# Order of ScalarE's work inside a step: both exponentials and the row of maxima ahead of the scaling and copying of expert weights

**Profile.** The page is one execution under the profiler, slowest core; times in us unless marked ns, Lnnn a source line. Parts: engine busy times, 40 slices in busy tenths (PEclk is TensorE's granted clock), DMA queues, the critical chain, the costliest instruction groups (busy, mean ns, idle before and its releaser), DMA issues.

```text
span 3360.1 us, 54861 instructions
## 1 busy us (share of the span) xinstructions
PE 2239.4 (67%) x17262; PEld 1505.0 (45%) x17262; DVE 1732.0 (52%) x3701; ACT 1423.3 (42%) x2741; POOL 1117.5 (33%) x1220
## 2 busy tenths in 40 slices
PE   4876558557657666676565695799776777777710
PEld 2443334334333333343233584699654555655510
DVE  4765446446546455564453353355454555554544
ACT  1544335334433333443233463577544444554410
POOL 0021341242133034313413203000455555555567
PEclk7988788778778778877787797899877877888855
DMA  4454444435434543434452564766666666666643
GB/s 126 136 154 128 143 130 141 134 109 158 132 114 148 180 151 123 130 117 142 147 175 95 168 204 139 251 218 220 197 197 191 198 196 202 205 202 203 193 128 112
DMA packets 320530, 540.96 MB, mean 161 GB/s; under 512 B 45744, under 2 KB 166864, under 8 KB 318672
## 3 DMA queue, kind: packets, MB, share of 16 engines
q1 hardware_dynamic: 240960, 357.81, 34.0%
q0 software_dynamic: 53760, 151.06, 14.3%
q10 hardware_dynamic: 25536, 28.58, 2.6%
HBM read 292.71 MB, written 269.75 MB: 167 GB/s over the span
## 4 chain that ended last, share of the span: by engine, by line
PE 43%; issue 15%; DVE 14%; another core or an unknown queue 13%; ACT 6%; DMA 3%; SPq 3%; POOL 2%; ACTq 1%; DVEq 0%; POOLq 0%
PE ps L936 5%; PE ps L917 4%; PE ps L919 4%; PE ps L918 4%; PE ps L863 4%; PE ps L829 3%; DVE mn L1391 3%; ACT pT L1063 2%; PE ps L979 2%; PE ps L804 2%; PE ps L978 2%; PE ps L977 2%; PE ps L851 2%; PE ps L876 2%
## 5 line engine op out<-in xcount | busy, mean ns | idle before, releaser
L1063 ACT ACTIVATE pT<-ps 128x1024 f16<-128x1024 f16 (+4 forms) x1376 | 780.4, 586 | 924.1 <-PE ps L853 417.3
L693 POOL DMA_INDIRECT ks<-y_sorted,idx x512 | 509.1, 994 | 480.9 <-DMA y_sorted<-work 290.4
L679 POOL DMA_INDIRECT x_sorted<-xhl,idx x512 | 510.7, 997 | 373.3 <-DVE idx L1446 222.2
L1391 DVE TENSOR_REDUCE mn<-ps 128x1 f32<-128x512 f32 (+3 forms) x704 | 424.3, 634 | 233.9 <-PE ps L831 163.1
L829 PE MATMUL ps<-ks,qs 96*128 96x512 bf16 (+3 forms) x1024 | 327.1, 352 | 316.7 <-DVE gu_lo L1324 142.0
L917 PE MATMUL ps<-pT,gu_hi 128*128 128x256 f16 x1408 | 414.3, 294 | 72.3 <-issue 50.7
L918 PE MATMUL ps<-pT,gu_hi 128*128 128x256 f16 x1408 | 413.3, 294 | 35.1 <-issue 34.6
L919 PE MATMUL ps<-pT,gu_lo 128*128 128x256 f16 x1408 | 413.2, 293 | 29.5 <-issue 29.1
L936 PE MATMUL ps<-identh,qs 128*128 128x128 f16 x2816 | 256.8, 232 | 108.5 <-issue 80.6
L851 PE MATMUL ps<-qs,ks 99*128 99x512 bf16 (+3 forms) x1024 | 322.8, 336 | 0.0
L663 POOL TENSOR_SCALAR tiny<-mv 128x4 f32<-128x4 f32 x16 | 3.0, 188 | 950.9 <-DVE mv L1528 950.9
(11 more groups left out here) (172 smaller groups left out, 3677.1 us busy)
## 6 DMA issues: line engine op xcount, KB each, us to landing
qs<-x_sorted SPq DMA_DIRECT2D x352, 256.0 KB
y_sorted<-work SPq DMA_DIRECT2D x352, 256.0 KB
x_sorted<-zeros_h SPq DMA_DIRECT2D x99, 256.0 KB
qk_parts<-pbuf SPq DMA_DIRECT2D x64, 384.0 KB, 3.1
qs<-qk_parts SPq DMA_DIRECT2D x64, 384.0 KB
ks<-qk_parts SPq DMA_DIRECT2D x64, 384.0 KB
qk_parts<-pbuf SPq DMA_DIRECT2D x64, 256.0 KB, 3.1
attention<-yev ACTq DMA_DIRECT2D x64, 256.0 KB
```

The costliest lines, as they stand in the source:

```text
L679: pool.indirect_dma_start(xsort[g][:, :], bass.IndirectOffsetOnAxis(ap=at, axis=0), xhl[:, t, :], None).then_inc(s_scat, 16)
L693: pool.indirect_dma_start(yg[:, n % NYG, :].bitcast(I32), None, ysort[g][:, :], bass.IndirectOffsetOnAxis(ap=at, axis=0)).then_inc(s_yg[n ...
L1063: return nc.scalar.activation(o, i, f, **k)
L1391: V.tensor_reduce(mn[:, tt, h0:h0 + nh], ps[:, odd_bank("max", at, m), 0:nh * n].rearrange("p (a n) -> p a n", a=nh), axis=AX.X, op=ALU.ma ...
```

**Timings so far.**

| | before |
|---|---|
| median of three runs | 3354.12 us (3349.6 to 3355.78) |
| the profiled execution, its own time | 3361.89 us |
| its span | 3360.1 us |
| PE busy | 2239.4 us (67%) |
| DVE busy | 1732.0 us (52%) |
| ACT busy | 1423.3 us (42%) |
| POOL busy | 1117.5 us (33%) |
| granted TensorE clock, mean | 0.806 |

**Reference program.**

```python
att = jnp.einsum('bhtd,bhsd->bhts', q, k) * scale
att = jnp.where(causal, att, jnp.float32(-jnp.inf))
att = jax.nn.softmax(att, axis=-1)
y = jnp.einsum('bhts,bhsd->bhtd', att, v)
...
x = _layernorm(x + attention(x))
logits = x @ gate_w.T
top_w, top_idx = jax.lax.top_k(softmax(logits), 8)
...
gu = x @ guw.T              # every expert: guw 256 x 256, dw 256 x 128
g, u = jnp.split(gu, 2, axis=-1)
y = u * jax.nn.silu(g) @ dw.T
acc = acc + y * w_e[:, None]
x = _layernorm(x + acc)
```

**Change tried.** In the attention stage, ScalarE's list of a step is put in another order. Before: first exponential, scaling of the expert's rows, the copies of the expert's weights, second exponential, the copy of the transposed input, the other jobs, the row of maxima. After: first exponential, second exponential, row of maxima, copy of the transposed input, scaling of the expert's rows, copies of the expert's weights, the other jobs. No instruction is added or removed, and the lists of the other engines stay as they are.

```diff
                     exp(i, g, k, 0)
+                    exp(i, g, k, 1)
+                    if k == TURN[0] and max_group(i, e) is not None:
+                        max_out(max_group(i, e))
+                    if e in SLOT_X and nxt:
+                        x_out(i + 1, SLOT_X.index(e))
                     if prep_step(i, e):
                         scale_rows(*prep_step(i, e))
                     if e > 0 and prep_step(i, e - 1):
                         prepare(*prep_step(i, e - 1))
-                    exp(i, g, k, 1)
-                    if e in SLOT_X and nxt:
-                        x_out(i + 1, SLOT_X.index(e))
                     if e in SLOT_X1 and end:
                         x1_out(i - 1, SLOT_X1.index(e))
                     if e in SLOT_V and nxt:
                         values(i + 1, SLOT_V.index(e))
                     for n in range(2):
                         if e in SLOT_PARTS[n][1:3] and nxt:
                             part_copy(i + 1, n, SLOT_PARTS[n][1:3].index(e))
-                    if k == TURN[0] and max_group(i, e) is not None:
-                        max_out(max_group(i, e))
```

**Predicted.** No engine is full; the time is the sum of handovers between TensorE, VectorE and ScalarE. About 30 us lost to TensorE's wait, less 8 us gained, makes 22 us more: 3376 us, between 3345 and 3400 us.

**After the run.** Change in run time: +0.79%.

The changed kernel took 3383.45 us (median of 10 executions, 3362.59 to 3393.04) against 3356.32 us for the kernel before, measured beside it (10 executions, 3343.94 to 3363.48). The ratio is 1.0079, with a 95% interval of 1.0056 to 1.0102: about 27 us slower. The profiled execution of the changed kernel took 3375.67 us; it is 14 us longer than the profiled one of before, half of the difference of the medians, so the traces are read for mechanisms and the medians for sizes.

A forecast was written before the change was run, and what follows sets the result against it.

The forecast's parts named there:

- 30 us for a wait of TensorE: In the preparations: 24 times 1.5 us is 36 us, some hidden in TensorE's waits for VectorE, so about 30 us lost.
- 8 us off for earlier exponentials: In attention steps: second exponential 1.4 us earlier at weight copies, 0.9 us at scaling; 5 to 10 us gained, 8 us taken.
- TensorE will stand about 1.5 us in each of the 32 preparations of an expert's weights: At transposes of scaled rows: ScalarE first waits for maxima's transposes, copies (0.59 us), scales (0.91 us); TensorE stands about 1.5 us.
- a stall of VectorE of about 20 us hides it in one preparation of four: One preparation in four precedes a 20 us VectorE stall, releaser unnamed in the trace, which should hide the delay; 24 count.

**Why the prediction was right in its sum and wrong in two of its terms.**

The forecast was 3376 us, 22 us slower; measured were 27 us slower. That the sum came so close is luck: the forecast added 30 us for a wait of TensorE and took 8 us off for earlier exponentials; measured, that wait costs 14 to 20 us, and the earlier exponentials bring a loss of 12 us as the kernel stands. The two errors cancel.

**The main cause.** The change costs 27 us through two things together: TensorE waits for the scaled rows of an expert's weights, and the earlier exponentials, which would pay for that wait, bring nothing, because the load of the attention's numerators then comes too late. The late load decides whether there is a loss at all. With the two loads of the numerators put ahead of six writes in the DMA queue, the change cost nothing that can be measured (0.9958 of before with it, 0.9966 without it, a ratio of 0.997 to 1.0015), though TensorE waited for the scaled rows in each preparation in that trace too. The traces put the cost at the place where the numerators are used: of the 32 steps of a sequence, the steps 17 to 25 (from ScalarE's copy `yev` at the one to that at the other), added over sequences 1 to 14, take 350.2 us in the changed kernel and 319.2 us in the kernel before, and with the loads early 315.7 us and 312.5 us. The wait for the scaled rows is the other part. With the row of maxima put back to the end of the step, which takes most of it away, the kernel still took 1.0037 of before (12 us), so that part is about 14 us of the 27. The two parts can't be cut cleanly: that run also put the writes and the load behind them back to their time, and with only the scaling moved a step earlier, with the exponentials and the row of maxima still first in their step, the whole loss was gone (1.0004, 0.9984 to 1.0024).

**Right: TensorE will stand about 1.5 us in each of the 32 preparations of an expert's weights.** Its transposes of the scaled rows start 1.86 us after those of the maxima in the changed kernel and 0.32 us in the kernel before, 1.54 us more; at step 10 it is 1.86 against 0.82 us. In the first preparation of sequences 2 to 8 TensorE stands for 6.8 to 9.0 us instead, which the forecast did not see, as the copy of the maxima ahead of the scaling is itself held there. ScalarE takes its list in order, and it stands in the wait for the transposes of the maxima with the scaling behind it. The Trainium skill ("Perfetto Trace Analysis", section "Tensor Engine Instruction (MATMUL, LD_WEIGHTS)") says that ScalarE's execution queue is strictly first in, first out; by that rule, the trace agrees, in that the scaling never starts ahead of the copy of the maxima.

**Right: a stall of VectorE of about 20 us hides it in one preparation of four.** In one such place TensorE waited 18.08 us for VectorE at the end of that stall where it was 18.17 us before, while the wait for the scaled rows ahead of it was 9.03 us.

**Wrong in size: about 30 us for that wait.** What the wait costs depends on the order around it. In the order of before, with only the scaling moved behind the row of maxima, the kernel took 1.0126 of before (1.0098 to 1.0155), 43 us, of which the longer wait at step 10 (3.11 us instead of 1.47 us, once in a sequence) is a part. With both exponentials first it costs 14 us (1.0079 of before against 1.0037, so 0.42%, give or take 0.31%) or 20 us (0.9958 against 0.9899, the numerators loaded early, so 0.60%, give or take 0.29%), since ScalarE's exponential is then ready when TensorE comes back: at step 26 the product with the values no longer waits the 1.68 us that it did.

**Wrong in sign: 8 us gained by the earlier exponentials.** This is the step that failed: the sum took 8 us off for exponentials that run earlier. Where nothing else stands in the way they gain 0.67% (give or take 0.30%), 23 us: 0.9899 of before against 0.9966, both with the numerators loaded early (the medians alone give 0.5%, 16 us). As the kernel stands they lose 12 us (1.0037, interval 1.0016 to 1.0058). I had counted only the waits for exponentials that would go (52.2 us in all, a few of them), not what waits at the end of the shortened group. There VectorE needs the numerators at step 17. In the kernel before it came 6.7 us after their load was issued (median of sequences 1 to 7) and mostly just found them: 6.4 us of waiting in all from 100 to 1900 us. In the changed kernel it waits 21.5 us in the same stretch. One instance, from the timeline of the changed kernel:

```profile
306.74 1.24 SPq L523 DMA_DIRECT2D ynum<-attention  x2
...
315.13 1.29 DVE L1617 TENSOR_TENSOR ynum<-ynum,xTden 128x512 f32<-128x512 f32 x2 [2.56 <-DMA ynum<-attention]
...
316.52 1.19 PE L874 MATMUL ps<-bias,ident 128*128 128x256 f32 x2 [3.26 <-issue]
```

and the same sequence in the kernel before:

```profile
298.95 1.36 SPq L523 DMA_DIRECT2D ynum<-attention  x2
...
305.73 1.29 DVE L1617 TENSOR_TENSOR ynum<-ynum,xTden 128x512 f32<-128x512 f32 x2
...
307.12 0.67 PE L874 MATMUL ps<-bias,ident 128*128 128x256 f32 x2 [0.65 <-issue]
```

The change makes the load itself later too. At step 10 ScalarE's copy of the parts now stands behind the row of maxima and the scaling; it starts 8.5 us after the copy `yev` at step 9 instead of 7.9 us, the six writes that need it are issued 0.6 us later, and the load behind them 15.6 us after `yev` instead of 14.8 us (medians of sequences 1 to 7). In these sequences this is most of it: VectorE is free for the numerators 21.4 us after `yev` in the changed kernel and 21.3 us before. In sequences 8 to 14, where no rows are scaled any more in these steps, it is free at 19.6 us instead of 21.0 us; there it is the shortened group that runs into the load.

**The clock takes its share.** Where the wait for the numerators leaves TensorE idle for long, the granted clock of what follows can be the lower level: in the changed kernel with the row of maxima last, 0.50 from 559.6 to 564.0 us after an idle time of 3.46 us, and a pair of the projection's matmuls takes 1.19 us instead of 0.67 us. After the idle time of 0.62 us, with the numerators loaded early, it stayed at 1.00. The Trainium skill ("TensorE: Matmul & The Clock Gate", section "Part 1: The HAM clock gate") describes this as a gate that halves TensorE's clock when it has been idle and that activity opens again. By that rule a wait costs more than its own length; these traces agree, with 1.2 GHz granted behind the 3.46 us. The length of the idle time alone doesn't decide it: with the row of maxima last, 1.98 us in sequence 1 were followed by 1.19 us a pair, and in the changed kernel 2.58 us in the same sequence by 0.67 us.

**The strongest rival to these reasons**, that the copies of the weights and the low half come late because they stand behind the second exponential, is not borne out: with that order kept and only the scaling a step earlier the kernel took 1.0004 of before (0.9984 to 1.0024), and with it kept, the row of maxima last and the numerators loaded early it took 0.9899.

How much of the loss is the waiting itself and how much the clock behind it can only be estimated, as no run held the clock fixed. In the steps 17 to 25 of sequences 1 to 14 the changed kernel takes 34.5 us more with the late loads than with the early ones. TensorE's idle time ahead of the projection is 22.7 us longer (31.4 against 8.7 us). The stretches at the lower clock account for at most 13.6 us more (time multiplied by one less the granted clock: 22.1 against 8.5 us). By this estimate the wait makes about two thirds and the clock one third.

That the kernel with the scaling a step earlier shows neither loss nor gain fits the same account: from step 9 to step 17 it takes 19.8 us instead of the 18.8 us of before, so that VectorE finds the numerators in sequences 2 to 7, and from step 17 to step 25 it takes 22.8 us instead of 24.1 us. Why its steps 9 to 17 are slower than those with the row of maxima last (17.1 us) stays open, and with it how much of the gain of the earlier exponentials is a granted clock that rises sooner.

**What to carry to other kernels.**

When work is moved earlier on one engine, look for what the shortened stretch runs into, transfers above all: a load that is just in time (no wait in the profile, a few microseconds from issue to use) is as much of a limit as one that is waited for, and it doesn't appear in any list of waits until the change is made. A job whose result another engine needs shouldn't stand in an in-order list behind a wait for that same engine. And when a gain fails to appear, try the change again with the suspected limit loosened, in all versions at once: here that turned a change that cost 0.79% into one that costs nothing, and showed a version that gains 1.0%, of which the early loads alone bring 0.34%.

**What I had not expected of the hardware.**

The six writes of one tensor's parts take 3.9 to 5.0 us on the queue that issues them (the kernels with the loads behind them), more than the 3.1 us that one of them needs to land, so their place in the queue's list counts for more than the transfer of one. And the granted clock in the group ahead of the projection is not the same in all orders: from 13 to 15 us after the copy `yev` at step 9 of sequence 4 it was 1.00 in the kernel with the row of maxima last and 0.50 in the kernel before, and that group took 17.1 us (median of seven) against 18.8 us. What keeps it low there is not shown: in the kernel before a product with the values waited 0.82 us, but in the changed kernel none waited in that group, and the clock was 0.50 as well.
